# Moving the block of weighted sums forward within the odd steps of the second attention

## Chip, cores and metric

The kernel runs on one core of a Trainium2 chip. The metric is the device time of one execution in microseconds, the lower the better. The engines are TensorE (PE, matrix products; PEld is its weight load), VectorE (DVE), ScalarE (ACT), GpSimdE (POOL) and SyncE (SP, which issues the DMAs). They run side by side and meet only at semaphores; each takes its own instructions in the order in which the program writes them.

## What is computed

The reference is one transformer block with modulated norms (adaLN) on two sequences of 1024 tokens of width 128. A first attention (16 heads, one shared key and value head, not causal) is followed by a second one, and by a mixture of 8 experts of which every token takes two. The change lies in the second attention:

```python
q = (16 heads of 8)   k, v = (4 heads of 8, each used by 4 query heads)   # after rope
scores = jnp.einsum('bqhd,bkhd->bhqk', q, k) * scale
scores = jnp.where(causal[None, None], scores, jnp.finfo(scores.dtype).min)
probs = jax.nn.softmax(scores, axis=-1)
attn = jnp.einsum('bhqk,bkhd->bqhd', probs, v).reshape(B, S, NH * HD)
x = x + jnp.einsum('bso,ho->bsh', attn, wo)
```

## The kernel before

`build` writes the program of each engine out by hand, one Python function per engine; the order of the statements is the order of the work. The first attention goes through 32 units (`UNITS`), then the second attention through 8 blocks (`HEADS`, index `J`: one batch and one query head of each of the four key groups), then come the experts.

**A block J of the second attention** has 12 steps (`FSTEPS`). A step is one tile of 128 keys against 512 queries: steps 0 to 3 belong to the first half of the queries (`c` = 0), steps 4 to 11 to the second. The causal mask shortens the query range: it is 512, 384, 256, 128 wide in steps 0 to 3, 512 in steps 4 to 8, then 384, 256, 128. In the order of the TensorE program (the loop over `J` and `step` at the end of the function for `pe`) a step is

- the first scores (L1664, `hh` = 0: two products into one half of the PSUM tile `SC`), which need that ScalarE has taken the exponential of what stood there (L747);
- half of the step's pieces. A piece (`max_pieces`, L1499 with the mask L1502) computes scores of the block after this one, J + 1, only to find their row maxima. It is written into one of three PSUM banks (two of tile `MX`, and `XP`) in turn. VectorE reduces it (`reduce_pieces`, L995 and L999), and `claim` lets the next user of a bank wait until that is done. A block has 38 pieces, spread over its steps by `SHARE` = (4, 3, 2, 2, 4, 4, 4, 4, 4, 3, 2, 2);
- the second scores (`hh` = 1), and the other half of the pieces;
- the turns of the table `BESIDE`: transposes and small products that take a bank from the same ring. Those that matter here are `("qa", J+1, 1)` in step 2 (L1432: turns the stacked queries `QSJ` that VectorE wrote with L983, L984 and L803 after the pieces of step 1; ScalarE copies the result out, L612), `("out", J-1, 1)` in step 3 (L1509: turns the weighted sums `OE` of the last block), and single ones in blocks 0, 1, 6 and 7, such as `("qkv", 7, 0)` in step 11 of block 1 (L1303);
- in odd steps, at their end, the block of weighted sums: `weigh2` (L1645) for the key tiles of the steps `step - 3` and `step - 2`, eight products of 32 rows of output each, summed up in the PSUM tile `PV`. The two of step 1 (tiles 10 and 11) belong to the block before.

`weigh2` waits for the exponentials (`exp2`), for GpSimd's mask on the diagonal (`tri2`, L476), and for its first key tile of a half until ScalarE has copied the old sums out of `PV` (`ov`). That copy, L726, is `sums2_out`; ScalarE makes it in step 2 behind the step's two exponentials and behind the copy L612, and in step 6 ahead of the exponentials:

```python
if kt == 0 and J * 2 + c:
    pe.wait_ge(s["ov"], J * 2 + c)
```

VectorE's program per step is: the step's reductions, then `stack_max` (steps 3 and 11), then `stack_q` (steps 1 and 6), then what the turns of the step need (`divide`, L1017 and L803, after `out`).

Of the kernel before, what the change touches and what calls it, by code (L numbers as in the profile page):

```python
# [39 lines left out]
PV2 = 12  # L40
# [113 lines left out]
def build(nc, a_x, Wq, bq, Wk, bk, Wv, bv, Wo, bo, ln1, ln2, wqkv, wo, gate, w13, w2, cin, wmod, rope, out):  # L154
    with ExitStack() as ctx:
# [138 lines left out]
        def bc(ap, n=NT):  # L294
            return ap.unsqueeze(1).to_broadcast([128, n, ap.shape[-1]])
# [957 lines left out]
        def _(pe):  # L1253
# [224 lines left out]
            def claim(use):  # L1478

                i = WHERE[use]  # L1480
                if isinstance(held[i], tuple):
                    taken(*held[i])
                elif held[i] is not None:
                    pe.wait_ge(s["m2red"], held[i] + 1)
                held[i] = use

            def max_pieces(some):
                for n, t, g, groups, masked, k0, w in some:
                    J, i = n // ITEMS, n % ITEMS
                    if i in (0, EARLY):  # L1490
                        c = 1 if i else 0
                        pe.wait_ge(s["qta"], 2 * J + c + 1)
                        if J % HPG == 0:
                            pe.wait_ge(s["kTa"], 2 * (J // HPG) + c + 1)
                            pe.wait_ge(s["kTd"], 2 * (J // HPG) + c + 1)
                    claim(n)
                    o = bank(n)[:, 0:groups * w].rearrange("p (g q) -> p g q", g=groups)
                    for k in range(groups):
                        ins = mm(o[:, k, :], QT[J % 2][:, t * 128:(t + 1) * 128], KT[J // HPG][g + k][:, k0:k0 + w],  # L1499
                                 start=k == 0, stop=groups == 1)  # L1500
                    if groups > 1:
                        ins = mm(o[:, :, w - 128:w], identR[:, :], bc(tri[:, CH - 128:CH], groups), start=False, stop=True)  # L1502
                    ins.then_inc(s["m2"], 1)
# [129 lines left out]
            def weigh2(J, pvi):  # L1633
                b, c = J // HPG, pvi // 4 and 1
                kt = pvi - 4 * c
                off, _ = rows(c, kt)
                pe.wait_ge(s["exp2"], J * ST2 + 2 * pvi + 2)
                if kt >= 4 * c:
                    pe.wait_ge(s["tri2"], J * 16 + 8 * c + 2 * (kt - 4 * c) + 2)
                if kt == 0 and J * 2 + c:  # L1640
                    pe.wait_ge(s["ov"], J * 2 + c)
                if pvi == 0 and J == 0:
                    pe.wait_ge(s["pve"], UNITS)
                for g in range(NG):
                    ins = mm(PV[32 * g:32 * g + 32, off:CH], V2[b][:, kt, g, :], weights_of(J, pvi)[:, g, off:CH],  # L1645
                             start=(kt == 0), stop=(kt == 4 * c + 3))
                ins.then_inc(s["pv2"], 1)

            for J in range(HEADS):
                b = J // HPG  # L1650
                for step in range(FSTEPS):
                    c, kt = step // 4 and 1, step if step < 4 else step - 4
                    off, _ = rows(c, kt)
                    if step in (0, 4):
                        pe.wait_ge(s["qdma"], 64 * (2 * J + c + 1))
                    some = maxima_beside(J, step)
                    for hh in range(2):
                        n = J * ST2 + 2 * step + hh
                        if n >= 2:
                            pe.wait_ge(s["exp2"], n - 1)  # L1660
                        else:
                            pe.wait_ge(s["exp"], UNITS * STEPS)
                        for g in (2 * hh, 2 * hh + 1):
                            ins = mm(SC[:, n % 2, g % 2, off:CH], KT[b][g][:, kt * 128:(kt + 1) * 128],  # L1664
                                     QT[J % 2][:, c * CH + off:(c + 1) * CH], start=True, stop=True)
                        ins.then_inc(s["main2"], 1)
                        half = (len(some) + 1) // 2
                        max_pieces(some[half:] if hh else some[:half])
                    for event in BESIDE.get((J, step), []):
                        claim(event)  # L1670
                        beside(*event)
                    if (J, step) == (0, 1):
                        pe.wait_ge(s["norm"], last)
                        denominators(last)
                    if (J, step) == (0, 4):
                        pe.wait_ge(s["norm"], UNITS)
                        out_part(3, 0)
                    if step % 2:
                        for pvi in (step - 3, step - 2):
                            if pvi >= 0:  # L1680
                                weigh2(J, pvi)
                            elif J:
                                weigh2(J - 1, PV2 + pvi)
            weigh2(HEADS - 1, 10)
            weigh2(HEADS - 1, 11)
            for use in held:
# [93 lines left out]
```

## Time and profile before

| | us |
|---|---|
| median of 3 runs | 1190.49 |
| lowest, highest | 1190.46, 1191.82 |
| the profiled execution | 1191.12 |
| its span in the trace | 1189.4 |
| second attention in it, first scores to last weighted sum | 734.4 to 1020.7 |

The page's first part gives the busy time of each engine over the whole span, the view by windows the same for stretches, the view of waits who waited for whom, and the timeline each instruction with its start. A matmul's shown length overlaps the next ones, so the pace of TensorE is read from the starts.

### The profile page before, as it was taken

The page shows a single profiled execution, that of the slowest core. Times are in us where ns is not written, and L with a number is a line of the kernel's source. Part 1 is how long each engine was busy: PE and PEld are TensorE (multiplying, and loading weights), DVE is VectorE, ACT ScalarE, POOL GpSimd, SP SyncE. Part 2 cuts the span into 40 slices and gives each one's busy share as a digit, 9 for nine tenths or more (in the row PEclk, how much of TensorE's full clock was granted, in tenths as well). Part 3 has the DMA queues.
Part 4 walks back from the last instruction along what each step waited for, and adds up shares of the span by engine and source line. Part 5 has one row for each costly group of instructions (what it writes and reads, how often), then busy time and mean ns, then how long its engine had stood idle before and what let it go on. Part 6 is the DMA issues. An engine that isn't in the chain of part 4 may idle for free.

```text
span 1189.4 us, 18245 instructions
## 1 busy us (share of the span) xinstructions
PE 1143.7 (96%) x6744; PEld 647.6 (54%) x6744; DVE 777.8 (65%) x1376; ACT 598.2 (50%) x874; POOL 623.5 (52%) x458
## 2 busy tenths in 40 slices
PE   5899999999999999999999998999999998999997
PEld 3444454445544445445444454565555564788886
DVE  6766666557666566766567756687877774566655
ACT  2255564444555445654445554475666668443221
POOL 1288888678897778988768965233211112100000
PEclk9699999999999999999999999999999999999999
DMA  6000000000000000000000000000000000000000
GB/s 202 1 1 2 1 2 1 1 1 1 2 1 1 1 1 2 1 1 2 1 1 2 1 1 2 1 2 2 1 2 1 2 2 1 1 1 1 19 1 18
DMA packets 9847, 8.48 MB, mean 7 GB/s; under 512 B 3360, under 2 KB 9248, under 8 KB 9504
## 3 DMA queue, kind: packets, MB, share of 16 engines
q1 hardware_dynamic: 9760, 7.32, 2.0%
q8 instruction: 54, 0.88, 0.3%
q14 instruction: 33, 0.27, 0.1%
HBM read 6.01 MB, written 1.05 MB: 6 GB/s over the span
## 4 chain that ended last, share of the span: by engine, by line
PE 84%; DVE 8%; issue 4%; ACT 3%; POOL 1%; DMA 0%; SPq 0%; DVEq 0%; ACTq 0%
PE SC L1408 19%; PE PV L1419 19%; PE MX L1382 6%; PE PV L1645 6%; PE MX L1719 5%; PE SC L1664 5%; PE MX L1499 4%; PE XP L1365 3%; PE XP L1426 3%; PE XP L1288 2%; DVE MC L921 2%; DVE M L999 2%; PE SC L1707 2%; PE SC L1709 2%; PE SC L1708 2%
## 5 line engine op out<-in xcount | busy, mean ns | idle before, releaser
L465 POOL TENSOR_TENSOR TS<-TS,P 128x1024 f32<-128x1024 f32 x192 | 456.5, 2378 | 90.4 <-ACT P L579 70.0
L921 DVE TENSOR_REDUCE MC<-MX 128x2 f32<-128x1024 f32 x246 | 301.1, 1224 | 160.2 <-PE MX L1382 156.6
L579 ACT ACTIVATE P<-SC 128x1024 f32<-128x1024 f32 x256 | 248.8, 1023 | 212.5 <-PE SC L1408 207.9
L1419 PE MATMUL PV<-P,V 128*64 128x512 f32 x1024 | 247.9, 602 | 0.0
L1408 PE MATMUL SC<-QHL,KK 64*128 64x512 f32 x1024 | 165.1, 400 | 0.0
L1419 PEld LDWEIGHTS PV<-P,V 128*64 128x64 f32 x1024 | 64.2, 136 | 115.6 <-issue 88.5
L747 ACT ACTIVATE P<-SC 128x1024 f32<-128x1024 f32 (+1 forms) x96 | 89.1, 952 | 62.4 <-PE SC L1664 61.9
L1382 PE MATMUL MX<-KK,QHL 64*128 64x512 f32 x492 | 113.0, 455 | 7.2 <-DVE MC L921 6.2
L476 POOL TENSOR_SCALAR_AFFINE_SELECT P<-P 128x256 f32<-128x256 f32 x64 | 26.0, 407 | 175.7 <-ACT P L747 175.6
L1408 PEld LDWEIGHTS SC<-QHL,KK 64*128 64x128 f32 x1024 | 94.2, 186 | 39.5 <-issue 23.9
L462 POOL TENSOR_TENSOR TS<-P 128x1024 f32<-128x1024 f32 x32 | 75.8, 2367 | 71.7 <-ACT P L579 71.7
L999 DVE TENSOR_REDUCE M<-MX 128x1 f32<-128x512 f32 (+2 forms) x128 | 83.7, 683 | 34.9 <-PE MX L1499 18.1
L1382 PEld LDWEIGHTS MX<-KK,QHL 64*128 64x128 f32 x492 | 46.7, 186 | 106.0 <-DVE MC L921 60.5
L1408 PE MATMUL SC<-QHL,KL 64*128 64x512 f32 x512 | 101.3, 392 | 0.0
L1408 PE MATMUL SC<-MWB,OM 64*128 64x512 f32 x512 | 101.0, 390 | 0.0
L783 ACT ACTIVATE P<-SC 128x512 f32<-128x512 f32 x64 | 38.2, 597 | 106.5 <-PE SC L1709 106.3
L803 DVE TENSOR_TENSOR P<-P,SC 128x512 f32<-128x512 f32 x64 | 43.9, 685 | 57.6 <-ACT P L783 57.5
L747 ACT ACTIVATE AT<-SC 128x512 f32<-128x512 f32 (+2 forms) x96 | 61.2, 671 | 24.5 <-PE SC L1664 23.1
L1719 PEld LDWEIGHTS MX<-W2T,P 128*128 128x128 f32 x512 | 60.2, 191 | 13.0 <-DVE P L803 12.3
L1719 PE MATMUL MX<-W2T,P 128*128 128x128 f32 x512 | 64.8, 280 | 2.1 <-DVE P L803 1.4
L587 ACT ACTIVATE QHL<-XP,bqs 128x512 fp32r<-128x512 f32 x31 | 21.3, 688 | 86.7 <-PE XP L1365 86.7
L995 DVE CUSTOM_DVE_ANT_0 TS<-MX,tri 128x384 f32<-128x384 f32 (+1 forms) x74 | 44.5, 618 | 16.6 <-PE MX L1499 16.0
(303 smaller groups left out, 1694.4 us busy)
## 6 DMA issues: line engine op xcount, KB each, us to landing
W13T<-in_L_ffn_w SPq DMA_DIRECT2D x1, 2048.0 KB, 8.1
X<-in_L_attn_x SPq DMA_DIRECT2D x2, 512.0 KB, 5.6
W2T<-in_L_ffn_w SPq DMA_DIRECT2D x1, 1024.0 KB, 9.9
MWB<-MR SPq DMA_DIRECT2D x64, 2.0 KB
out<-AT SPq DMA_DIRECT2D x4, 256.0 KB, 2.3
wqs<-in_L_attn_Wq SPq DMA_DIRECT2D x1, 512.0 KB, 4.1
wos<-in_L_attn_Wo SPq DMA_DIRECT2D x1, 512.0 KB, 5.5
QTA<-MWB SPq DMA_DIRECT2D x32, 2.0 KB
```

Source lines behind the costliest of these rows:

```text
L462: pool.tensor_tensor(TS[:, U % 2, :], buf1(0), buf1(1), ALU.add).then_inc(s["sum"], 1)
L465: pool.tensor_tensor(TS[:, U % 2, :], TS[:, U % 2, :], buf1(kt), ALU.add).then_inc(s["sum"], 1)
L579: act.activation(buf1(kt), SCW[:, kt % 2, :], ACT.Exp, scale=DK ** -0.5).then_inc(s["exp"], 1)
L747: act.activation(weights_of(J, step)[:, 2 * hh:2 * hh + 2, off:CH], SC[:, n % 2, :, off:CH], ACT.Exp, scale=HD ** -0.5).then_inc(s["exp2"], 1)
L921: dve.tensor_reduce(MC[:, i % 2, :, i // 2], place(T, i), AX_X, ALU.max).then_inc(s["mred"], 1)
L999: ins = dve.tensor_reduce(M2[:, t, g:g + groups, k], src.rearrange("p (g q) -> p g q", g=groups), AX_X, ALU.max)
L1382: ins = mm(o[:, h, :], QH[T % QBUFS][own, t * 128:(t + 1) * 128], KK[b][own, kc * CH:(kc + 1) * CH], start=True, stop=True)
L1408: ins = mm(SC[:, kt % 2, h, :], k, q[own, :], start=(term == 0), stop=(term == 3))
L1419: ins = mm(PV[64 * h:64 * h + 64, :], V1[b][:, kt, :], buf1(kt)[:, h * CH:(h + 1) * CH], start=(kt == 0), stop=(kt == NT - 1))
L1645: ins = mm(PV[32 * g:32 * g + 32, off:CH], V2[b][:, kt, g, :], weights_of(J, pvi)[:, g, off:CH], start=(kt == 0), stop=(kt == 4 * c + 3))
L1664: ins = mm(SC[:, n % 2, g % 2, off:CH], KT[b][g][:, kt * 128:(kt + 1) * 128], QT[J % 2][:, c * CH + off:(c + 1) * CH], start=True, stop=True)
L1719: ins = mm(MX[:, c, t * 128:(t + 1) * 128], G[:, c, f, t * 128:(t + 1) * 128], W2T[:, e, f * D:(f + 1) * D], start=(f == 0), stop=(f == 1))
```

## The change

In odd steps, the weighted sums move from the end of the step to directly behind the second scores, that is ahead of the second half of the pieces and ahead of the turns (and, in block 0, of the two extra calls). The same instructions are issued, with the same waits in front of each.

```diff
+            def sums_behind(J, step):
+
+                for pvi in (step - 3, step - 2):
+                    if pvi >= 0:
+                        weigh2(J, pvi)
+                    elif J:
+                        weigh2(J - 1, PV2 + pvi)
+
...
                         ins.then_inc(s["main2"], 1)
                         half = (len(some) + 1) // 2
+                        if hh and step % 2:
+                            sums_behind(J, step)
                         max_pieces(some[half:] if hh else some[:half])
...
-                    if step % 2:
-                        for pvi in (step - 3, step - 2):
-                            if pvi >= 0:
-                                weigh2(J, pvi)
-                            elif J:
-                                weigh2(J - 1, PV2 + pvi)
```

TensorE in block 4, from the end of step 1 to the turn `qa` of step 2, before (L1499 is a piece, L1645 the weighted sums, L1664 scores, L1432 the turn):

```order
L1499 MATMUL MX<-QHL,QTS 128x384 [waits s_qtb]
L1645 MATMUL PV<-AT,V 32x256 [waits s_tri2,s_exp2]
L1645 MATMUL PV<-AT,V 32x256 x3
L1645 MATMUL PV<-AT,V 32x128 [waits s_tri2,s_exp2]
L1645 MATMUL PV<-AT,V 32x128 x3
L1664 MATMUL SC<-QTA,KK 128x256 [waits s_exp2]
L1664 MATMUL SC<-QTA,KL 128x256
L1499 MATMUL MX<-KK,QTS 128x512 [waits s_m2red]
L1664 MATMUL SC<-QTA,QHL 128x256 [waits s_exp2]
L1664 MATMUL SC<-QTA,QHL 128x256
L1499 MATMUL XP<-KL,QTS 128x512 [waits s_m2red]
L1432 MATMUL MX<-ident,QSJ 128x128 [waits s_qsj,s_m2red]
```

And the same stretch of the changed kernel, where the scores are L1672:

```order
L1645 MATMUL PV<-AT,V 32x256 [waits s_tri2,s_exp2]
L1645 MATMUL PV<-AT,V 32x256 x3
L1645 MATMUL PV<-AT,V 32x128 [waits s_tri2,s_exp2]
L1645 MATMUL PV<-AT,V 32x128 x3
L1499 MATMUL MX<-QHL,QTS 128x384 [waits s_qtb]
L1672 MATMUL SC<-QTA,KK 128x256 [waits s_exp2]
L1672 MATMUL SC<-QTA,KL 128x256
L1499 MATMUL MX<-KK,QTS 128x512 [waits s_m2red]
L1672 MATMUL SC<-QTA,QHL 128x256 [waits s_exp2]
L1672 MATMUL SC<-QTA,QHL 128x256
L1499 MATMUL XP<-KL,QTS 128x512 [waits s_m2red]
L1432 MATMUL MX<-ident,QSJ 128x128 [waits s_qsj,s_m2red]
```

The piece of step 1 now stands behind the weighted sums, next to the scores of step 2. The turn, which waits for `qsj`, stands where it stood.

TensorE in step 3 of the same block, from the second scores on, before (L1509 is the turn `out`):

```order
L1664 MATMUL SC<-QTA,QHL 128x128 [waits s_exp2]
L1664 MATMUL SC<-QTA,QHL 128x128
L1499 MATMUL XP<-QHL,QTS 128x512 [waits s_m2red]
L1509 MATMUL MX<-ident,OE 128x128 [waits s_ov,s_qta]
L1509 MATMUL MX<-ident,OE 128x128 x3
L1645 MATMUL PV<-P,V 32x512 [waits s_ov,s_tri2,s_exp2]
L1645 MATMUL PV<-P,V 32x512 x3
```

and changed:

```order
L1672 MATMUL SC<-QTA,QHL 128x128 [waits s_exp2]
L1672 MATMUL SC<-QTA,QHL 128x128
L1645 MATMUL PV<-P,V 32x512 [waits s_ov,s_tri2,s_exp2]
L1645 MATMUL PV<-P,V 32x512 x3
L1645 MATMUL PV<-P,V 32x384 [waits s_tri2,s_exp2]
L1645 MATMUL PV<-P,V 32x384 x3
L1499 MATMUL XP<-QHL,QTS 128x512 [waits s_m2red]
L1509 MATMUL MX<-ident,OE 128x128 [waits s_ov,s_qta]
L1509 MATMUL MX<-ident,OE 128x128 x3
```

The wait for `ov` now stands directly behind the second scores; the piece and the turn, which come with their own waits, follow the weighted sums.

TensorE in step 7, from the second scores on, before:

```order
L1664 MATMUL SC<-QTA,QHL 128x512 [waits s_exp2]
L1664 MATMUL SC<-QTA,QHL 128x512
L1499 MATMUL XP<-QHL,QTS 128x512 [waits s_ao]
L1499 MATMUL MX<-KK,QTS 128x384 [waits s_m2red]
L1645 MATMUL PV<-P,V 32x512 [waits s_ov,s_exp2]
L1645 MATMUL PV<-P,V 32x512 x3
L1645 MATMUL PV<-P,V 32x512 [waits s_exp2]
L1645 MATMUL PV<-P,V 32x512 x3
```

and changed:

```order
L1672 MATMUL SC<-QTA,QHL 128x512 [waits s_exp2]
L1672 MATMUL SC<-QTA,QHL 128x512
L1645 MATMUL PV<-P,V 32x512 [waits s_ov,s_exp2]
L1645 MATMUL PV<-P,V 32x512 x3
L1645 MATMUL PV<-P,V 32x512 [waits s_exp2]
L1645 MATMUL PV<-P,V 32x512 x3
L1499 MATMUL XP<-QHL,QTS 128x512 [waits s_ao]
L1499 MATMUL MX<-KK,QTS 128x384 [waits s_m2red]
```

The two pieces, which wait for VectorE (`ao`, `m2red`), now come last in the step. The programs of the other engines are unchanged.

## Rows read from the trace of the kernel before

**Rows 1.** The page, first part: busy us, share, instructions of TensorE.
```profile
PE 1143.7 (96%) x6744; PEld 647.6 (54%) x6744; DVE 777.8 (65%) x1376; ACT 598.2 (50%) x874; POOL 623.5 (52%) x458
```

**Rows 2.** Windows, blocks 0, 1, 4, 7: PE, PEld, DVE, ACT, POOL busy, granted clock.
```profile
734.39:780.38 45.99, 43.05 (x231) 24.06 (x229) 30.30 (x81) 23.38 (x33) 11.73 (x23) 1.00 0.01 1
780.38:816.52 36.14, 35.09 (x233) 21.60 (x229) 28.59 (x79) 26.15 (x51) 13.05 (x33) 1.00 0.01 2
...
885.49:919.46 33.97, 33.32 (x221) 19.90 (x217) 25.43 (x66) 21.33 (x30) 6.46 (x16) 1.00 0.01 1
...
989.61:1022.20 32.59, 26.93 (x201) 14.53 (x198) 11.01 (x49) 23.97 (x42) 7.53 (x21) 1.00 0.00 1
```

**Rows 3.** Waits, blocks 1 to 5: us in total, times, longest.
```profile
PEld MX L1499 <- DVE M L999: 7.2, 24, 0.4
...
PE MX L1509 <- ACT OE L726: 1.1, 4, 0.3
```

**Rows 4.** Timeline, block 4, steps 1 to 3: start, length, engine, line, [idle before].
```profile
889.63 0.51 PE L1664 MATMUL SC<-QTA,QHL 128*128 128x384 f32 x2
...
889.98 0.34 PE L1499 MATMUL MX<-QHL,QTS 128*128 128x384 f32 x1
...
890.24 0.86 PE L1645 MATMUL PV<-AT,V 128*32 128x256 f32 x16
...
890.35 0.56 DVE L995 CUSTOM_DVE_ANT_0 TS<-MX,tri 128x384 f32<-128x384 f32 x1
...
890.83 0.22 DVE L983 CAST QSJ<-qkr 128x128 fp32r<-128x128 f32 x1
...
891.03 0.39 PE L1664 MATMUL SC<-QTA,KK 128*128 128x256 f32 x1
...
891.46 0.28 DVE L803 TENSOR_TENSOR QSJ<-qkr,QSJ 128x128 fp32r<-128x128 f32 x1
...
892.07 0.60 PE L1432 MATMUL MX<-ident,QSJ 128*128 128x128 f32 x4
...
892.71 0.60 ACT L612 ACTIVATE QTS<-MX 128x512 fp32r<-128x512 f32 x1
...
892.97 0.33 PE L1664 MATMUL SC<-QTA,QHL 128*128 128x128 f32 x2
...
893.20 0.59 ACT L726 ACTIVATE OE<-PV 128x512 f32<-128x512 f32 x1
...
893.94 0.63 PE L1509 MATMUL MX<-ident,OE 128*128 128x128 f32 x4 [0.26 <-ACT OE L726]
...
894.49 1.71 PE L1645 MATMUL PV<-P,V 128*32 128x512 f32 x16
...
896.13 0.50 PE L1664 MATMUL SC<-QTA,KK 128*128 128x512 f32 x1
```

**Rows 5.** Timeline, block 4, step 7 and the start of step 8.
```profile
905.90 0.63 PE L1664 MATMUL SC<-QTA,QHL 128*128 128x512 f32 x2
...
906.31 0.29 DVE L803 TENSOR_TENSOR AT<-XP,RC 128x128 f32<-128x128 f32 x1
...
906.66 0.51 PE L1499 MATMUL XP<-QHL,QTS 128*128 128x512 f32 x1
...
907.25 0.44 PE L1499 MATMUL MX<-KK,QTS 128*128 128x384 f32 x1
...
907.62 1.92 PE L1645 MATMUL PV<-P,V 128*32 128x512 f32 x16
...
909.48 0.50 PE L1664 MATMUL SC<-QTA,KK 128*128 128x512 f32 x1
...
910.43 0.56 DVE L995 CUSTOM_DVE_ANT_0 TS<-MX,tri 128x384 f32<-128x384 f32 x1 [1.57 <-PE MX L1499]
```

**Rows 6.** Timeline, block 1, step 11: the turn qkv.
```profile
814.03 0.92 PE L1303 MATMUL MX<-WQKVT,HT 128*128 128x192 f32 x4 [0.37 <-DVE V L906]
```

**Rows 7.** Timeline, block 0, step 2, TensorE alone.
```profile
743.70 0.66 PE L1432 MATMUL MX<-ident,QSJ 128*128 128x128 f32 x4 [1.55 <-DVE M L995]
```

## Prediction

> **What bounds the kernel now.** I read the page's first part first. TensorE is busy 96% of the span [rows 1], but that figure is modelled and can't show a short stall, so it only says that nothing else is near it. The windows by block come next [rows 2]: a block such as block 4 takes 33.97 us, VectorE works 25.43 of them (75%) and ScalarE 21.33 (63%), and the clock is granted in full. The view of waits tells what TensorE's queue stands for in between: for banks, that is for VectorE's reductions (7.2 us in 24 waits of one group in blocks 1 to 5), and in four blocks for ScalarE's copy of the sums, 0.3 us each [rows 3]. Last the timeline of block 4 [rows 4, 5]. Look at the starts, not the lengths: a start gives TensorE's pace. It goes from instruction to instruction without a hole except around the late turns and pieces. So both count here: TensorE's own work, which the change leaves as it is, and the places where its in-order queue stands for VectorE or ScalarE, which the change moves. I counted those for one block and multiplied.
>
> **What the change removes and adds.** No instruction is added. It swaps, in each odd step, the weighted sums (W) with the second pieces and the turns. W takes 0.79 us in step 1 (890.24 to 891.03), 1.64 in step 3 (894.49 to 896.13) [rows 4] and 1.86 in step 7 (907.62 to 909.48) [rows 5]. A piece that stood ahead of W now comes W later; scores and exponentials keep their distance, since scores, W, pieces and turns of two steps add up to the same as before. W's own inputs are two and three steps old, and the second scores ahead of it already wait for exponentials that are one step old, so `exp2` and `tri2` cost it nothing. The DMAs don't move.
>
> *Step 1 to step 2: a turn that is late.* This is the main cost. VectorE writes the queries that the turn `qa` of step 2 needs only after it has reduced the last piece of step 1. Before, that piece starts at 889.98, its reduction at 890.35, the casts at 890.83, and the third ends at 891.46 + 0.28 = 891.74; the turn starts at 892.07 [rows 4], with at most 0.33 to spare. In the changed order the second scores start at the same 889.63 and take 0.35; with 0.05 for the switch, W starts at 890.03 and the piece at 890.82. Its reduction starts some 0.45 later and the casts end 891.74 - 890.35 = 1.39 after that, at 892.66. With 0.2 for the handover the turn starts at 892.86: **+0.8 us**, since TensorE has only the scores and two pieces of step 2 to do in between. Queued behind the turn on TensorE is all of step 3; on ScalarE, the copy L612.
>
> *Step 3: W behind the copy of the old sums.* ScalarE starts L612 0.64 after the turn (892.07 to 892.71), L726 0.49 after that (893.20), and what waits for it starts 0.15 after its end (893.79 to 893.94) [rows 4]. Before, that was the turn `out`, with the piece already issued. Now it is W, with the piece and the turn behind. From a turn at 892.86: L612 at 893.50, L726 at 893.99 to 894.58, W at 894.73 to 896.37, then the piece (0.3) and the turn (0.55, as from 893.94 to 894.49). Step 4 starts at 897.2 instead of 896.13: **+1.1 us for both**. The copy alone, with the turn on time, would cost 893.94 + 1.64 + 0.3 + 0.55 = 896.43, so 0.3 of it. On TensorE's queue the Trainium skill says (TensorE: Matmul & The Clock Gate, engine queue depths) that weight loads are pulled ahead but matmuls never pass each other. By that rule the waits above are paid in full, as summed; could matmuls pass, the piece would slip ahead of W and the 0.3 would be nil. That L1509 stood 0.26 idle with W's matmuls, whose inputs were there, behind it [rows 4] agrees.
>
> *Step 7: waits that W now covers.* Here the change gives. The second scores start at 905.90. The two pieces stood for banks, which VectorE freed late because it was behind with `stack_q` and `divide` (906.31 + 0.29 = 906.60, the first piece at 906.66; the second at 907.25), and step 8 starts at 909.48, 3.58 later [rows 5]. Now W starts at once: scores 0.57, W 1.86, pieces 0.52, so 2.95: **-0.6 us**.
>
> *The debt on VectorE.* Before, VectorE reduced the late pieces under W and stood idle at its end, 1.57 us ahead of step 8 [rows 5]. Now W leaves it idle first, and a piece, and in step 3 the divide, land directly ahead of the next step's pieces. Where four pieces follow (steps 4, 6, 8), I count the part that isn't done by then as TensorE's wait: 0.15 in step 4, 0.1 in steps 6 and 8 each, some **+0.25**. It is an estimate from reductions of about 0.6 us (890.35 to 890.83 is a narrow one [rows 4]).
>
> Sum per block: 1.1 - 0.6 + 0.25, rounded down to **+0.7**, and the chain holds for blocks 1 to 6, whose step 1 holds both W and `stack_q`: +4.2. Block 2 writes its keys after step 5's pieces, later by that step's W (0.8), of which half shows: +0.4. In block 1 the turn `qkv` of step 11 stood 0.37 for VectorE [rows 6], which W now covers: -0.4. Block 0 has no W in step 1; its turn in step 2 is late anyway, by 1.55 [rows 7], and the waits in its steps 3 and 7 shrink: -0.3. Block 7 has no pieces and no `stack_q`; its turns moved behind W aren't missed before the experts start (ScalarE sets its pace: 23.97 busy of 32.59 [rows 2]): 0. Together +3.9. The profiled execution took 1191.12 (span 1189.4), 0.6 above the median of 1190.49; against the median the forecast is **1194.4 us**, +0.33%. A measurement of this kernel tells 0.2%, 2.4 us, from no change, so this lies over the line.
>
> **Bounds.** What no row shows is how TensorE goes from scores to W and from W to a piece, and how VectorE's debt works out. The first is between nothing and the 0.26 from a piece to W (889.98 to 890.24) [rows 4], of which the piece itself is the larger part, so I took 0.05 ahead of W and, in step 7, 0.1 behind the scores. The turn's delay is at least 0.79 - 0.33 = 0.5, if all of the spare counts, and at most 1.1, if none of it counts and the handovers are slow. The debt is between -0.2 (W gives VectorE time for the first pieces) and +0.6 (a whole reduction per block). With 0.3 for the copy and -0.6 in step 7 a block costs 0 to 1.4; with -0.3 from the other blocks that is 1190.2 to 1198.6.
>
> **Rivals.**
> 1. *Zero sum (chance 0.18).* The turn is late, but VectorE catches up while TensorE stands, so that the waits for banks in steps 4 to 8 vanish and step 7's gain comes on top. For it: VectorE has a quarter of the block free [rows 2]. Against: the reductions needed are issued by the same TensorE that stands. Per block 0 to 0.2: 1190.5 to 1191.5.
> 2. *Faster (chance 0.12).* W becomes a cover in every odd step: it gives VectorE 0.8 to 1.9 us for the first pieces ahead of the second ones. If the turn of step 2 isn't late (the point is whether the casts end within some 1.25 us of the piece's start: 0.2 for the piece and the 1.04 from 891.03 to 892.07 [rows 4]), each block wins 0.6 in step 7 and the 0.26 that stood idle in step 3: 6 x 0.9 and 0.7 in blocks 0 and 1 make -6, so 1184.4. Against: reduction and casts need 0.45 + 1.39 = 1.84.
> 3. *Slower still (0.11).* Step 7 gives nothing, since VectorE arrives there later than before: 6 x 1.3 = 8, 1198.5.
> 4. *The clock (0.02).* Two holes of about 0.8 us now stand 2 us apart in each block. In block 0 TensorE stood 1.55 us [rows 7], and the granted clock there was 1.00, the 2.4 GHz level [rows 2]. Were it to fall to 1.2 GHz for the 6 us around the holes, those would double: +36, 1226. The Trainium skill (same page, psum-queue depth-cycling) tells of a kernel whose short idle times between groups of matmuls made the clock swing; the trace so far speaks against it here.
>
> That the change doesn't do what it says has no room: the order of the instructions is written out and shows it.
>
> **Numbers.** The forecast's own case has 0.57, its range 1191.5 to 1198. Of it 0.08 lies below the line of 1192.9, so slower is 0.57 - 0.08 + 0.11 + 0.02 = 0.62, same 0.18 + 0.08 = 0.26, faster 0.12. The range takes in the zero sum and the third rival: 1188.5 to 1198.6; the fast rival and the clock stay out, 0.14.
>
> **What would show it.** In the changed trace of block 4: the turn L1432 in step 2 shows an idle time of about 0.8 with VectorE's cast as releaser; W in step 3 stands for L726; in step 7, W follows the second scores directly and the pieces come without a wait; block 4 takes about 34.7 us, block 0 slightly less than 45.99, block 7 the same 32.6. The forecast is wrong if the turn starts within 0.2 us of its last piece, or if blocks 2 to 5 take less than 34.

## The result, and the profile after

| | us |
|---|---|
| changed kernel, median of 20 runs | 1193.4 (1192.14 to 1198.25) |
| kernel before, median of 20 runs beside it | 1190.79 (1189.96 to 1191.98) |
| ratio, 95% interval | 1.0033 (1.0025 to 1.0041) |
| profiled execution of the changed kernel | 1192.34, span 1190.6 |

The changed kernel is slower, and the median lies within 1.0 us of the forecast (1194.4) and inside the range. How much slower depends on what is compared: the medians differ by 2.6 us (0.22%), the ratio of all runs is 0.33%. The ratio is higher because the 20 runs of the changed kernel lie in two groups, eleven from 1192.1 to 1193.6 us (their median is 1192.7, 1.9 us or 0.16% above the kernel before) and nine from 1195.7 to 1198.3, while the 20 of the kernel before all lie under 1192. So whether it is over the line of 0.2% hangs on the upper group, of which the last section tells what is known. The working behind the forecast does less well than its number: several of its terms are off, and they happen to make up for each other.

The busy times say as little as before. The page of the changed kernel, first part (beside [rows 1]):

```profile
PE 1140.0 (96%) x6744; PEld 646.6 (54%) x6744; DVE 778.2 (65%) x1376; ACT 598.8 (50%) x874; POOL 624.9 (52%) x458
```

The windows of the changed kernel, one row per block 0 to 7, from first scores to first scores (columns as in [rows 2]):

```profile
733.03:778.05 45.02, 42.23 (x231) 24.13 (x230) 30.25 (x81) 23.40 (x33) 11.68 (x23) 1.00 0.01 1
778.05:813.97 35.92, 34.54 (x230) 21.50 (x228) 27.13 (x73) 26.19 (x51) 13.42 (x32) 1.00 0.01 2
813.97:851.21 37.24, 34.35 (x226) 20.97 (x225) 29.50 (x77) 23.63 (x34) 7.34 (x17) 1.00 0.01 2
851.21:885.67 34.46, 33.08 (x217) 19.90 (x216) 25.42 (x68) 21.41 (x30) 6.57 (x16) 1.00 0.01 2
885.67:920.41 34.74, 33.15 (x218) 19.93 (x216) 25.37 (x66) 21.42 (x30) 6.57 (x16) 1.00 0.00 1
920.41:954.87 34.46, 33.12 (x217) 19.93 (x216) 25.27 (x66) 21.41 (x30) 6.57 (x16) 1.00 0.01 2
954.87:990.92 36.05, 35.02 (x237) 22.28 (x236) 26.81 (x67) 23.79 (x47) 6.78 (x17) 1.00 0.01 2
990.92:1023.02 32.10, 26.60 (x194) 13.76 (x193) 12.26 (x52) 23.70 (x42) 7.50 (x20) 1.00 0.00 1
```

The same blocks took 45.99, 36.14, 35.02, 33.95, 33.97, 33.96 and 36.19 us before. The differences are -0.97, -0.22, **+2.22**, +0.51, +0.77, +0.50 and -0.14, together +2.67. The medians differ by 2.6. The two profiled spans differ by only 1.2, because the first attention, which is the same code, ended 1.36 us earlier in this execution (733.03 against 734.39) and what follows block 7's start took 0.1 less. In the traces of all kernels the first attention ends at 733.0 to 735.2 us, so a single span can't tell 2 us; the lengths of blocks can.

The view of waits of the changed kernel, blocks 1 to 5, TensorE alone (us in total, times, longest):

```profile
PE PV L1645 <- ACT OE L726: 3.2, 5, 0.6
PE MX L1432 <- DVE QSJ L803: 1.7, 4, 0.4
PE MX L1499 <- DVE M L999: 0.9, 2, 0.6
PE MX L1432 <- ACT KL L607: 0.9, 1, 0.9
PE XP L1432 <- DVE QSJ L803: 0.4, 1, 0.4
```

Two of the waits forecast are there, once per block: the turn L1432 for VectorE's third cast (0.42), and the weighted sums L1645 for ScalarE's copy L726 (0.64), in place of the turn L1509 [rows 3]. Two rows were not forecast in this form, L1499 at 0.6 and L1432 for ScalarE's L607 at 0.9; both lie in block 2.

The timeline of the changed kernel, block 4, steps 1 to 3 (beside [rows 4]):

```profile
889.72 0.51 PE L1672 MATMUL SC<-QTA,QHL 128*128 128x384 f32 x2
890.15 0.86 PE L1645 MATMUL PV<-AT,V 128*32 128x256 f32 x16
...
890.94 0.44 PE L1499 MATMUL MX<-QHL,QTS 128*128 128x384 f32 x1
...
891.42 0.56 DVE L995 CUSTOM_DVE_ANT_0 TS<-MX,tri 128x384 f32<-128x384 f32 x1 [0.94 <-PE MX L1499]
...
892.16 0.23 DVE L984 CAST QSJ<-qkr 128x128 fp32r<-128x128 f32 x1
892.31 0.29 DVE L803 TENSOR_TENSOR QSJ<-qkr,QSJ 128x128 fp32r<-128x128 f32 x1
...
892.74 0.63 PE L1432 MATMUL MX<-ident,QSJ 128*128 128x128 f32 x4 [0.42 <-DVE QSJ L803]
...
893.40 0.60 ACT L612 ACTIVATE QTS<-MX 128x512 fp32r<-128x512 f32 x1 [0.66 <-PE MX L1432]
...
893.90 0.59 ACT L726 ACTIVATE OE<-PV 128x512 f32<-128x512 f32 x1
...
894.63 1.71 PE L1645 MATMUL PV<-P,V 128*32 128x512 f32 x16 [0.64 <-ACT OE L726]
...
896.97 0.48 PE L1672 MATMUL SC<-QTA,KK 128*128 128x512 f32 x1
```

See the order of causes: W ahead of the piece leaves VectorE idle for 0.94; its reduction and casts come later; the turn stands 0.42; ScalarE's two copies follow the turn; W of step 3 stands 0.64 for the second. From the second scores of step 1 to step 4 it is now 7.25 us, and was 6.50.

The same, step 7 (beside [rows 5]):

```profile
907.30 0.63 PE L1672 MATMUL SC<-QTA,QHL 128*128 128x512 f32 x2
...
907.86 1.92 PE L1645 MATMUL PV<-P,V 128*32 128x512 f32 x16
...
909.72 0.50 PE L1499 MATMUL XP<-QHL,QTS 128*128 128x512 f32 x1
...
910.05 0.33 PE L1499 MATMUL MX<-KK,QTS 128*128 128x384 f32 x1
...
910.23 0.39 PE L1672 MATMUL SC<-QTA,KK 128*128 128x512 f32 x1
910.25 0.69 DVE L999 TENSOR_REDUCE M<-XP 128x1 f32<-128x512 f32 x1 [1.06 <-PE XP L1499]
```

Here the waits for banks are gone: 2.93 us from the second scores to step 8, and 3.58 before.

Read so for every step (from its first scores to the next step's), changed minus before, in us:

| block | 0 | 1 | 2 | 3 | 4 | 5 | 6 | 7 | 8 | 9 | 10 | 11 |
|---|---|---|---|---|---|---|---|---|---|---|---|---|
| 3 | -0.11 | 0.11 | **0.51** | 0.13 | 0.16 | -0.02 | 0.17 | **-0.64** | 0.15 | 0.10 | -0.10 | 0.05 |
| 2 | 0.06 | 0.09 | 0.51 | 0.13 | 0.16 | -0.03 | **0.73** | -0.62 | 0.16 | -0.08 | **1.05** | 0.06 |
| 1 | -0.11 | 0.11 | 0.50 | 0.14 | 0.16 | -0.03 | 0.14 | -0.66 | 0.16 | -0.06 | 0.15 | **-0.72** |
| 6 | -0.09 | 0.09 | 0.51 | 0.13 | 0.16 | **-0.42** | 0.07 | -0.38 | -0.03 | -0.29 | 0.07 | 0.04 |
| 0 | 0.01 | 0.01 | 0.00 | -0.23 | 0.04 | **-0.78** | 0.27 | **-1.21** | 0.63 | -0.16 | 0.48 | -0.03 |

Block 5 is as block 3; block 4 too, but for 0.40 in step 4, where a piece stood 0.28 for its bank. The experiments take this table apart.

### The profile page after: what moved, and what is told of

It is laid out like the page before. It is cut to its first block, busy times and chain, and to the rows that moved or that the text cites. A ratio compares the mean times of both kernels' runs of the same rounds, so it can differ in the third digit from the quotient of the medians.

```text
span 1190.6 us, 18245 instructions
## 1 busy us (share of the span) xinstructions
PE 1140.0 (96%) x6744; PEld 646.6 (54%) x6744; DVE 778.2 (65%) x1376; ACT 598.8 (50%) x874; POOL 624.9 (52%) x458
## 3 DMA queue, kind: packets, MB, share of 16 engines
HBM read 6.01 MB, written 1.05 MB: 6 GB/s over the span
## 4 chain that ended last, share of the span: by engine, by line
PE 84%; DVE 7%; issue 4%; ACT 3%; POOL 1%; DMA 0%; SPq 0%; ACTq 0%; DVEq 0%
PE SC L1408 19%; PE PV L1419 19%; PE MX L1382 6%; PE PV L1645 6%; PE MX L1723 5%; PE MX L1499 4%; PE SC L1672 4%; PE XP L1365 3%; PE XP L1426 3%; PE XP L1288 2%; DVE MC L921 2%; PE SC L1711 2%; PE SC L1713 2%; PE SC L1712 2%; DVE M L999 2%
## 5 line engine op out<-in xcount | busy, mean ns | idle before, releaser
L803 DVE TENSOR_TENSOR P<-P,SC 128x512 f32<-128x512 f32 x64 | 43.9, 686 | 57.6 <-ACT P L783 57.5
L995 DVE CUSTOM_DVE_ANT_0 TS<-MX,tri 128x384 f32<-128x384 f32 (+1 forms) x74 | 44.9, 618 | 20.4 <-PE MX L1499 20.0
```

## Experiments

**One odd step at a time.** Each kernel has the new position in one odd step only (below the one for step 7, only_7; only_1 and only_3 are alike):

```diff
-                        if hh and step % 2:
+                        if hh and step % 2 and (step == 7):
                             sums_behind(J, step)
...
+                    if step % 2 and not (step == 7):
+                        sums_behind(J, step)
```

Step 1 alone:

> Only the weighted sums of step 1 are moved behind the second scores, all other steps as before. Theory (late turn): the casts for the turn of step 2 come 0.8 us later, the turn 0.6 us later, and with it the copies L612 and L726 and the turn of step 3; step 7 gains nothing: blocks 1 to 6 take 0.6 us more each, so +3.6 and 1194.4 us against 1190.8 (1.003). Rival (a price on TensorE itself for standing between scores and piece, paid in every odd step): a sixth of the whole, +0.4 us. Rival (VectorE's debt ahead of steps with four pieces): step 1 is followed by steps with two pieces, so 0.

Measured: 1194.88 us, ratio 1.0032 (1.0021 to 1.0044). Blocks 1 to 5 are 0.58 to 0.62 longer each, and all of it lies in step 1 (+0.1) and step 2 (+0.5). Block 6 is 0.79 longer, with another 0.19 in step 3.

Step 7 alone:

> Only the weighted sums of step 7 are moved, all other steps as before. Theory: the two late pieces of step 7 stood for banks, which the sums now cover: -0.65 us in each of blocks 0 to 6, less some 0.1 that VectorE is later in step 8: -3.5 to -4.5, so 1186.8 us (0.9967). Rival (a price on TensorE itself in every odd step): +0.4 us. Rival (VectorE's debt eats it): within 1 us of before.

Measured: 1187.78 us, ratio 0.9982 (0.9971 to 0.9993): faster than before. Blocks 1 to 5 are 0.49 to 0.53 shorter: -0.65 in step 7, of which step 8 gives back 0.15. The forecast of 1186.8 fits the lower runs (seven, 1186.2 to 1187.8); the other five lie at 1190.8 to 1191.2.

Step 3 alone:

> Only the weighted sums of step 3 are moved. Theory: the turn of step 2 is on time, and the sums stand for L726 directly behind the second scores instead of a piece later: +0.3 us in blocks 1 to 6 by the prediction, and VectorE's debt ahead of step 4 adds 0.15: +2.7, so 1193.5 us at most and 1192.5 at least. Rival (price only by the late turn): 0 from before.

Measured: 1194.2 us, ratio 1.0036 (1.0023 to 1.005), above the 1193.5 that I expected at most; in the profiled execution 1.5 us come from the clock (last section). Blocks 1 to 6 are 0.28 to 0.31 longer, block 4 0.53. But this is not the 0.3 of the copy: step 3 is only 0.13 longer, and step 4 another 0.16 (0.40 in block 4), in which VectorE catches up with a piece that was issued late.

In blocks 0 to 5 the amounts of steps 1, 3 and 7 in these three kernels, with what the step behind gives or takes, are those of the table above to within 0.03. So there the effects of the single positions add. In block 6 they don't: step 7 alone gives -0.56, and -0.38 in the changed kernel. Steps 9 and 11 were not moved alone. That a late turn makes up for itself in steps 4 to 8, on which the first rival rested, is not seen: in only_1 these steps stay as they were, to 0.04.

**The changed kernel once more:**

> The changed kernel itself, unaltered, for its repeats and a second trace. Its 20 runs so far lie in two groups, 11 from 1192.1 to 1193.6 us and 9 from 1195.7 to 1198.3, while those of the kernel before all lie from 1190.0 to 1192.0. Theory (late turn and late copy): the waits come from fixed places in the program, so the trace again shows L1432 of step 2 standing for the casts and L1645 of step 3 standing for L726 in blocks 1 to 6; median 1193 to 1195, a ratio of 1.002 to 1.004. The spread is open: either the granted clock dips once in some executions (a window with a granted clock under 1.00 in the second attention), or the start differs; if the trace falls into the upper group, it tells which.

Measured: 1196.05 us (1192.58 to 1197.5, 10 runs), ratio 1.0032 (1.0019 to 1.0045). The median lies above the 1193 to 1195 that I expected, because six of the ten runs fell in the upper group. Its blocks repeat those of the first trace to 0.03. What was found on the spread is told at the end.

**The late turn taken away.** VectorE makes the three casts of step 1 before the last piece's reduction, no longer behind it:

```diff
-                    reduce_pieces(maxima_beside(J, step))
+                    early = J and step == 1 and (J, step) in STACK
+                    if early:
+                        reduce_pieces(maxima_beside(J, step)[:2])
+                        stack_q(*STACK[J, step])
+                        reduce_pieces(maxima_beside(J, step)[2:])
+                    else:
+                        reduce_pieces(maxima_beside(J, step))
...
-                    if (J, step) in STACK:
+                    if (J, step) in STACK and not early:
```

> The changed kernel, but VectorE writes the queries for the turn of step 2 (L983, L984, L803) ahead of the reduction of the last piece of step 1 instead of behind it, in blocks 1 to 6, where it stands idle under the weighted sums for 0.94 us. Theory (late turn): the turn L1432 of step 2 no longer stands, L612 and L726 come 0.6 us sooner and L1645 of step 3 stands for L726 some 0.3 us less or not at all; -0.5 us in each of six blocks, so 1190.4 us or 0.9975 of the changed kernel, about level with the kernel before. Rival (price on TensorE itself): no change from 1193.4. Rival (VectorE's debt): the last piece is reduced later by 0.8 us and TensorE stands for its bank instead: 1193 or more.

Measured: 1191.49 us, ratio 0.9992 (0.998 to 1.0004). Each of blocks 1 to 6 is 0.6 shorter than in the changed kernel, all of it in step 2. The median, 1.1 above what I expected, is again one of two groups (five runs at 1188.7 to 1189.2, six from 1191.5 to 1193.7); in the traced execution, of the upper group, the clock took 1.3 us. The timeline of that kernel (mid_q), block 4, TensorE, steps 2 and 3:

```profile
892.01 0.60 PE L1438 MATMUL MX<-ident,QSJ 128*128 128x128 f32 x4
...
893.87 0.64 PE L1651 MATMUL PV<-P,V 128*32 128x512 f32 x4 [0.64 <-ACT OE L726]
```

The turn (now L1438) waits for nothing. The weighted sums (L1651) still stand 0.64, where I had expected half of that or nothing: with the turn on time, ScalarE's exponentials and L612 are what L726 is behind.

**The wait for the copy taken away too.** ScalarE copies the old sums out (L726) ahead of the turn's copy L612:

```diff
+                    if J and step == 2:
+                        sums2_out(J - 1, 1)
...
-                    if J and step == 2:
-                        sums2_out(J - 1, 1)
```

> mid_q (queries written ahead of the last piece's reduction), and in addition ScalarE copies the old sums out of PV (L726) ahead of the copy of the turn (L612) in step 2 of blocks 1 to 7, not behind it. Theory (the weighted sums of step 3 stand for L726): L726 ends some 0.5 to 0.6 us sooner against TensorE's work, and the sums of step 3 start without a wait: -0.3 us in each of six blocks, so a lower group at 1187 where mid_q has 1188.8. Rival (something else holds step 3, the mask or the exponentials): no change from mid_q.

Measured: 1186.97 us, ratio 0.997 (0.9959 to 0.9981), faster than before. Another 0.64 in each of blocks 1 to 5 (0.42 in block 6), in step 3; I had put it at 0.3. The timeline of that kernel (mid_q_ov), block 4, both engines in step 3:

```profile
889.33 0.61 ACT L726 ACTIVATE OE<-PV 128x512 f32<-128x512 f32 x1
...
889.76 0.33 PE L1678 MATMUL SC<-QTA,QHL 128*128 128x128 f32 x2
890.08 1.71 PE L1651 MATMUL PV<-P,V 128*32 128x512 f32 x16
...
892.41 0.48 PE L1678 MATMUL SC<-QTA,KK 128*128 128x512 f32 x1
```

W starts 0.32 after the second scores and waits for nothing. From those scores to step 4 it is 2.65 us.

**The two reorderings without the change** (before_q_ov), as a control:

> The kernel before with the same two reorderings on VectorE and ScalarE and TensorE's order untouched. By my theory they only pay where the weighted sums stand early: before, turn qb of step 2 waited for nothing and the sums of step 3 waited about 0.26 us for the copy, so the blocks get 0 to 0.3 us shorter each, and the median is 1189 to 1190.8. If the whole gain of mid_q_ov comes from the reorderings and the moved weighted sums only cost, the blocks fall by 1.0 us or more each and this kernel is at about 1184.

Measured: blocks 1 to 6 are 0.18 to 0.23 shorter each, most of the 0.26 that L1509 stood. So of mid_q_ov's gain over the changed kernel, 1.25 per block, only some 0.2 is there without the moved sums: the rest is a wait that the early position itself had brought. Against the kernel before, a block such as block 3 is 0.73 shorter with both and 0.18 shorter with the reorderings alone. Its time, 1192.4 us, ratio 1.001 (1.0001 to 1.002), misses what I expected (1189 to 1190.8) although the blocks did what they should. In its profiled execution (1190.74) 1.6 us is the clock again; most of the other runs lie another 1 to 2.5 us higher, and none of them is traced.

**Block 2.** The timeline of the changed kernel, block 2, steps 5 and 9 to 10:

```profile
834.22 0.50 PE L1499 MATMUL MX<-KK,QTS 128*128 128x512 f32 x1 [0.63 <-DVE M L999]
...
845.53 0.60 PE L1432 MATMUL MX<-ident,AT 128*128 128x128 f32 x4
...
846.22 0.59 ACT L607 ACTIVATE KK<-MX 32x512 fp32r<-32x512 f32 x1 [1.97 <-PE MX L1432]
846.82 0.59 ACT L607 ACTIVATE KL<-MX 32x512 fp32r<-32x512 f32 x1
847.44 1.09 ACT L747 ACTIVATE AT<-SC 128x512 f32<-128x512 f32 x2
847.95 0.63 PE L1432 MATMUL MX<-ident,AT 128*128 128x128 f32 x4 [0.88 <-ACT KL L607]
```

Block 2 also stacks and turns the keys of the second batch. In step 5 VectorE casts them (L963, L964 and L803, 832.61 to 833.56) and reduces the next pieces behind that, so a bank comes free late: 0.63. In step 9 the turn of the first half of the keys now stands behind W; ScalarE starts its two copies only then and sits idle for 1.97 before them, and the second half's turn in step 10 stands 0.88 for the bank. The test is mid_q_ov with the old position in these two steps of block 2 alone:

```diff
-                        if hh and step % 2:
+                        if hh and step % 2 and ((J, step) not in ((2, 5), (2, 9))):
...
+                    if step % 2 and not ((J, step) not in ((2, 5), (2, 9))):
+                        sums_behind(J, step)
```

> The kernel of the run mid_q_ov (the change, VectorE's early cast, ScalarE's early row sums), with the old position in steps 5 and 9 of block 2 alone. If the change's extra loss in block 2 comes from the two turns that stand behind the weighted sums there (the stacked keys after step 5, turn kt of step 9 with ScalarE's copies behind it), block 2 falls from 36.0 us to about 34.3 (it pays what its neighbours pay, 0.64 to 0.75 less than before's 35.02), the others stay, and the median is about 1185.3, 0.4 to 0.5% below before. If the loss belongs to another step of block 2, it stays near 36.0 and the median at 1187.

Measured: 1184.66 us (1183.65 to 1185.58), ratio 0.9946 (0.9932 to 0.996). The windows of that kernel (best2), blocks 1 and 2:

```profile
779.56:814.23 34.67, 34.36 (x229) 21.52 (x228) 27.12 (x73) 26.22 (x51) 13.30 (x32) 1.00 0.01 2
814.23:848.44 34.21, 33.88 (x226) 21.06 (x226) 29.40 (x78) 23.64 (x34) 7.28 (x17) 1.00 0.00 1
```

Block 2 falls from 36.00 to 34.21, the others stay. Step 6 loses its 0.73 and step 10 its 1.05. Both positions went back together, so the test shows where the loss sits, and the timeline above which waits make it up.

**Do the amounts add?** The table gives +0.17 to step 6 and -0.02 to step 5 for the new position in step 5 of blocks 1, 3, 4 and 5. The next kernel (best3) takes that back:

```diff
-                        if hh and step % 2 and ((J, step) not in ((2, 5), (2, 9))):
+                        if hh and step % 2 and (not (1 <= J <= 5 and step == 5 or (J, step) == (2, 9))):
...
```

> The kernel of the run best2, with the old position also in step 5 of blocks 1, 3, 4 and 5. In the traces so far each step's position adds its own amount, from step start to step start: the new position in step 5 makes step 6 about 0.16 longer and step 5 0.02 shorter in those blocks. If such amounts add, each of the four blocks falls by 0.13 to 0.15 (block 3 from 33.20 to about 33.06), some 0.5 to 0.6 us in all, and the median is about 1184.1. If the cost in step 6 comes from another step of the new order, or from the two reorderings, the blocks stay.

Measured: block 1 goes from 34.67 to 34.53, block 3 from 33.20 to 33.05, block 4 from 33.44 to 33.31, block 5 from 33.20 to 33.08: they add. Median 1182.88 us (1182.78 to 1184.81, 5 runs), ratio **0.9936 (0.9923 to 0.995)**, the fastest of all. The intervals of best2 and best3 overlap; that best3 is faster rests on the lengths of the blocks.

**Do blocks and medians agree?** Take from the traces the time from block 0's start to the end, each kernel minus the one before, and beside it the same difference of the medians: only_1 +3.8 and +3.7, only_7 -3.6 and -3.4, only_3 +3.3 and +3.5, mid_q +0.3 and +0.3, not_b7 +6.8 and +6.5, only_b7 0.0 and +0.1, delay +3.2 and +3.4, best2 -6.6 and -6.2, best3 -7.1 and -7.4. They agree to 0.5 us, which speaks for reading the cost of an order from its blocks. Three do not, because the median and the traced execution are of different groups: again (+6.6 and +4.9), mid_q_ov (-0.6 and -3.7) and before_q_ov (+0.4 and +1.6).

**Block 7 and the clock.** Part of the runs of the changed kernel lie some 4 us above the rest. In the trace of `again` the clock was low at the end of block 7, so I tried that block's order by itself: the change in blocks 0 to 6 only (not_b7), and in block 7 only (only_b7).

```diff
-                        if hh and step % 2:
+                        if hh and step % 2 and (J < 7):
...
+                    if step % 2 and not (J < 7):
+                        sums_behind(J, step)
```

> The changed kernel with block 7 left in the order of before. About half of the changed kernel's executions lie 4 us above the others; a trace of such a one shows the granted clock at 0.50 from 1019.7 to 1028.4, at the end of block 7 and the start of the experts, and one of mid_q shows a shorter fall at the same place. Theory B (block 7's own order brings the clock down, by the turns and small products that now follow the sums): with block 7 as before, the upper group shrinks to what the kernel before shows (3 of 48 executions), and the median falls from 1193.4-1196 to 1193. Theory P (it hangs on when the block arrives, not on its order): the upper group stays, a third to a half of the executions. By the theory of the late turn the lower group is at 1192.5 in either case.

Measured: 1197.11 us (1195.69 to 1197.91, 5 runs), ratio 1.0052 (1.0039 to 1.0066), all five as high as the upper runs, with blocks 0 to 6 as in the changed kernel.

> Only block 7 has the new order, blocks 0 to 6 that of before. Block 7 takes 32.6 us in either order by the forecast, so the lower group is at 1190.8. Theory B: half of the executions lie 4 us above that. Theory P: as with the kernel before, hardly any do.

Measured: 1190.71 us, ratio 1.0004 (0.9995 to 1.0013). The order within block 7 costs nothing, as forecast. None of its 11 runs lies 4 us higher, and with the old order in block 7 (not_b7) all five do, so this order is not what lowers the clock. The other idea was that it hangs on when block 7 comes. Before, with six more score products in block 1 and nothing moved:

```diff
-                        for g in (2 * hh, 2 * hh + 1):
+                        for g in (2 * hh, 2 * hh + 1) * (4 if (J, step, hh) == (1, 4, 0) else 1):
```

> The kernel before with six more score matmuls (repeats of the two of block 1, step 4, first half; the result is the same). They cost about 6 x 0.22 = 1.3 us there at most. If the lower granted clock near 1018 to 1028 us hangs on when block 7 arrives, this kernel, whose block 7 arrives near 991 as the changed kernel's does, has part of its executions some 3 to 4 us above the others, at a mean granted clock of 0.984 to 0.987, and its lower group is at about 1191.8. If it belongs to the changed order, all executions stand together at 1191.2 to 1193 with a mean granted clock of 0.988 or more.

Measured: block 1 is 1.41 longer, the other blocks are as before, but the median is 1194.22 us, 3.4 above before (ratio 1.0026, 1.0016 to 1.0036), and the lowest of 9 runs is 1193.34. Of these 3.4, 1.4 are the added products; in the profiled execution, the lowest, 1.65 more are the clock. So the low clock comes with the order of before too, here with a shift of 1.4 us; that the shift brings it is not shown by one trace. The two groups that I expected didn't show, nor did runs at 1191.8.

## Why the prediction was right, and where it was not

By its own steps, per block (block 3 of the table unless another is named):

- **The late turn, +0.8.** Right in mechanism, 0.6 in size (only_1, and mid_q takes exactly that away). The idle time by which it was to be known, about 0.8, is 0.42. The failing part is one addend: reduction and casts were put at 1.39, as before, and took 1.18 (891.42 to 892.60). The missing 0.21 is one cast, L984, 0.45 long before and 0.23 now; why is in the last section.
- **The copy, 0.3 more.** Step 3 is 0.13 longer, with the turn late or on time. Alone (only_3) it was 0.30, which matches the number by accident: half of it is VectorE's debt in step 4. That L1509 stood 0.26 before (in all of blocks 1 to 5, one of them in the other bank) says nothing on whether matmuls pass each other, as I had read it: the weighted sums behind it wait for the same copy (`ov`). The changed trace does show it: the bank of the piece behind W was free at 893.81, W stood until 894.63, and the piece came behind it, at 896.27. What I had not seen is how much stood to be won: in the new position W waits 0.64, and taken away (mid_q_ov) it turns the +0.13 into -0.51.
- **Step 7, -0.6.** Right: -0.64, and 2.93 us where 2.95 was summed.
- **The debt, +0.25.** Too small. The parts as I listed them, 0.15, 0.1 and 0.1, already make 0.35; measured are 0.16, 0.17 and 0.15 in steps 4, 6 and 8. As listed, only step 4 was right. Step 6's is the price of the moved sums of step 5 (best3).
- **Not in the sum:** steps 0, 5, 9, 10 and 11, -0.08 together.
- The sum of **+0.7 per block** became +0.5 in blocks 3 and 5 and +0.77 in block 4. That block 4, for which 34.7 was forecast, took 34.74 is luck: 0.24 of it is one more wait for a bank in step 4 than its neighbours have. Against the 0.75 before rounding, the turn and the copy came out 0.35 less (0.11, 0.51 and 0.13 in steps 1 to 3, where 1.1 was summed), the debt 0.23 more, and step 7 and the small steps 0.12 less.
- **Block 2, +0.4 on top.** This was the worst: +1.7 on top of blocks 3 and 5. Keys written late was right (step 6 costs 0.56 more than in block 3), but the turns of the keys in steps 9 and 10, with ScalarE's copies between them, I had not followed: 1.15 more.
- **Block 1, -0.4 in step 11.** The step gave -0.72. The 0.37 that the turn `qkv` stood [rows 6] is gone, and so is the piece's wait ahead of it (813.21 to 814.03 before; 813.12 to 813.45 now).
- **Block 6** was forecast like the rest, +0.7, and is -0.14. Its odd steps 5, 7 and 9 hold single turns that wait for a bank; in step 5 the product L1270 came 0.59 after its piece (968.74 to 969.33) and comes 0.24 after it now (971.95 to 972.19). The profile of before had these; I had looked at block 4 and carried it over.
- **Block 0, -0.3:** -0.97. The odd steps 3 to 11 give 2.4 (0.23 in step 3, 0.78 in step 5, which I had not named, and 1.21 in step 7), and 1.4 is given back in steps 4, 6, 8 and 10. Its turn of step 2 stands 1.57 as it stood 1.55 [rows 7].
- **Block 7, 0:** from its start to the end 0.1 less; only_b7 confirms it.

So +3.9 was forecast and +2.67 came: blocks 0, 1 and 6 took 2.0 less than I counted, blocks 3 to 5 0.3 less, block 2 1.1 more. That the median lies within 1.0 us of the forecast owes something to this, and something to the clock, which was no term of the sum: the lower eleven runs have their median at 1192.7, 1.7 under the forecast. That the ratio of 0.33% is the very one forecast is chance for the same reason. Rival 1 (zero sum) falls, as VectorE's catching up takes time from TensorE in the even steps and gives none. Rival 3 falls with step 7. Rival 2 was right on the cover in step 7 and wrong on its condition in this kernel. Made true by itself, in mid_q, the condition is not enough, as the wait for the copy stays (0.9992); with both waits gone, in mid_q_ov, the kernel is faster (0.997). Rival 4 falls as it was put: at the two holes of each block the granted clock stayed 1.00. The clock did count, but at the end of block 7, and whether the change has a part in that is open.

## What to carry to other kernels

Moving a long block of ready work forward on an in-order engine covers waits behind it and delays the producers ahead of it: list, step by step, what each later instruction of the engine feeds, and put that consumer's own work early on its engine too. Here the same move costs 0.2 to 0.3% alone, and the kernel gains 0.64% once VectorE's casts and ScalarE's copy are pulled forward and six odd steps (step 5 of blocks 1 to 5, step 9 of block 2) are left as they were. And a block that looks like its neighbours is not to be taken from them: blocks 0, 1, 2 and 6, which hold extra turns, are where the sum went wrong. And where two runs of one program can lie 4 us apart, a change of 2 us is read from the lengths of its parts, not from the median.

## What the runs showed of the hardware

**The granted clock at the end of block 7.** The windows of the second run of the changed kernel (`again`, profiled execution 1197.01 us), five microseconds each, granted clock in the third column from the end:

```profile
1015.00:1020.00 5.00, 4.55 (x38) 2.91 (x32) 1.20 (x12) 1.73 (x3) 1.11 (x3) 0.95 0.00 2
1020.00:1025.00 5.00, 5.00 (x36) 2.07 (x35) 3.09 (x24) 1.15 (x4) 1.33 (x4) 0.50 0.00 0
1025.00:1030.00 5.00, 4.19 (x20) 3.31 (x13) 0.55 (x2) 2.10 (x3) 0.00 (x0) 0.53 0.02 3
```

And of the delayed kernel:

```profile
1015.00:1020.00 5.00, 4.57 (x24) 1.67 (x23) 3.27 (x31) 0.63 (x2) 0.04 (x1) 0.66 0.00 0
```

0.50 is the level of 1.2 GHz. TensorE is least busy in block 7, 26.9 of 32.6 us [rows 2], and its clock falls there in some executions. In the seven traces that show a fall it begins 24.3 to 28.2 us after block 7's first scores. What it costs can be read from the time between these and the end of the span:

| clock near 1010 to 1030 us | kernels | block 7's start to the end |
|---|---|---|
| 1.00 throughout | before, changed, only_1, only_7, only_b7, best2, best3 | 199.7 to 199.9 |
| 0.66 to 0.73 in the lowest window of 5 us | only_3, mid_q, before_q_ov, delay | 201.1 to 201.4 |
| 0.50 in a whole window | again, not_b7, mid_q_ov | 203.7 to 203.9 |

So the low clock is worth 1.3 to 1.7 us or about 4, as much as the whole change. It comes with either order of the sums and with either order of block 7. What decides it is open. The shift of 1.4 us came with it, but block 7's start does not sort the kernels (none at 983.2, 986.1, 990.9 and 992.8 us; long at 984.1 and 992.1; one kernel with and one without at 988.9). Nor does TensorE's work ahead of the fall: in the three stretches of 4 us from block 7's start + 16 it is busy 3.81, 2.94 and 3.63 us in `again`, where the clock then fell, and 3.81, 2.94 and 3.62 in the first trace of the same program, where it did not. The changed kernel is met by it more often, with 15 of its 30 runs in the upper group, where the kernel before has 3 of 93 (beside all kernels) at 1194.6 to 1195.0, the others under 1192.3; but none of the 10 runs of best2 and best3 lies so high, so it doesn't come with the new order as such. Each kernel but the changed one was traced once, and the runs without a trace show only their mean clock, 0.983 to 0.991. The Trainium skill (TensorE: Matmul & The Clock Gate, What's actually happening) puts the level down to TensorE's recent activity and says that the moment of its change varies from run to run of the same kernel; the first agrees with where it falls here, the second with its coming in some executions of the same program.

**A cast beside GpSimd.** The timeline of the kernel before, block 4, GpSimd and VectorE:

```profile
891.05 0.41 POOL L476 TENSOR_SCALAR_AFFINE_SELECT P<-P 128x256 f32<-128x256 f32 x1 [0.82 <-ACT P L747]
891.09 0.45 DVE L984 CAST QSJ<-qkr 128x128 fp32r<-128x128 f32 x1
```

The cast L984 started at 891.09 and took 0.45, to 891.54, which is 0.08 behind the end of GpSimd's instruction. In the second attention of this trace the cast took 0.45 in six of seven cases in which it lay beside a GpSimd instruction, and 0.23 in the six in which it did not; the reductions of a bank (L995, 512 wide) took 0.66 to 0.69 in both. The seventh lay beside an instruction of 0.20 us, which ended before the cast would have ended anyway. How far it goes shows in the first attention, where the same cast meets a long instruction:

```profile
672.28 2.38 POOL L465 TENSOR_TENSOR TS<-TS,P 128x1024 f32<-128x1024 f32 x1
672.31 2.43 DVE L984 CAST QSJ<-qkr 128x128 fp32r<-128x128 f32 x1
```

The cast took 2.43 us, again to 0.08 behind GpSimd's end: it is held until that is through. In all of these GpSimd's instruction started first. In the changed order the cast of block 4 starts first, at 892.16, and takes 0.23, while GpSimd's, which starts at 892.32, takes 0.54 where it took 0.41. So the change took 0.21 off the cast, and off the late turn. The Trainium skill (SBUF — State Buffer, who interferes with whom) says that a cast can take the pair of ports that VectorE shares with GpSimd, which is held for a whole instruction, and that a reduction never does. The trace agrees for the cast, which ends 0.08 behind GpSimd's instruction whether that is short or long; and L995 was indeed not slowed, though it is a custom reduction and not the plain one of which the page speaks.
